# Layer 0 experts on gap-free rows: 131 blocks by index and 20 extra passes in place of 152 padded blocks

**Profile.** One profiled execution on the slowest core, in us unless ns is written; L12 is line 12 of the kernel. 1 busy time (PEld: TensorE's weight loads), 2 busy tenths in 40 slices (PEclk: granted clock), 3 DMA queues, 4 the chain that ended last, 5 costly groups with the idle time before them and its releaser, 6 DMA issues. The chain is left out here.

```text
span 2052.1 us, 47209 instructions
## 1 busy us (share of the span) xinstructions
PE 1704.3 (83%) x14383; PEld 1487.0 (72%) x14383; DVE 1117.6 (54%) x3547; ACT 875.4 (43%) x1800; POOL 790.7 (39%) x840
## 2 busy tenths in 40 slices
PE   5888419999999999999999597888866409999990
PEld 3555319999999999999999364555655408888880
DVE  2788816666656665666565693776577701222214
ACT  2655314444444444444444384555411104444440
POOL 6888741111111111111111352333278744554550
PEclk9989759999999999999999798998866559999995
DMA  5333231221222222222221474222111027666647
GB/s 131 111 104 101 67 91 47 54 59 47 54 55 50 58 52 49 61 49 49 61 49 34 130 277 150 84 85 83 29 41 39 16 67 217 182 173 164 167 124 252
DMA packets 227940, 190.61 MB, mean 93 GB/s; under 512 B 27428, under 2 KB 197447, under 8 KB 225779
## 3 DMA queue, kind: packets, MB, share of 16 engines
q1 hardware_dynamic: 198880, 147.16, 26.6%
q0 software_dynamic: 20224, 32.04, 5.1%
q10 hardware_dynamic: 8594, 8.40, 1.2%
HBM read 112.60 MB, written 85.24 MB: 96 GB/s over the span
## 5 line engine op out<-in xcount | busy, mean ns | idle before, releaser
L1048 POOL DMA_INDIRECT YT<-e_y_t,e_place x152 | 148.5, 977 | 698.2 <-DVE e_y_t L1175 681.5
L1065 PE MATMUL ps<-e_xT,e_w1s 128*128 128x128 f32 x2432 | 323.1, 276 | 0.4 <-ACT e_xT L1124 0.4
L1071 PE MATMUL ps<-e_xT,e_w3s 128*128 128x128 f32 x2432 | 322.2, 276 | 0.0
L1087 PE MATMUL ps<-w,e_g_t 128*128 x2432 | 321.3, 275 | 0.0
L1117 ACT ACTIVATE e_gate_t<-ps 128x512 f32<-128x512 f32 x304 | 181.5, 597 | 285.0 <-PE ps L1065 285.0
L1065 PEld LDWEIGHTS ps<-e_xT,e_w1s 128*128 128x128 f32 x2432 | 297.7, 193 | 0.6 <-ACT e_xT L1124 0.6
L1071 PEld LDWEIGHTS ps<-e_xT,e_w3s 128*128 128x128 f32 x2432 | 297.0, 193 | 0.0
L1087 PEld LDWEIGHTS ps<-w,e_g_t 128*128 128x128 f32 x2432 | 295.7, 192 | 0.2 <-issue 0.2
L1161 DVE TENSOR_TENSOR e_g_t<-e_gate_t,ps 128x512 f32<-128x512 f32 x304 | 209.2, 688 | 105.6 <-PE ps L1071 103.6
L2147 POOL DMA_INDIRECT YT<-i_y_t,i_place x160 | 155.4, 971 | 177.9 <-DVE i_y_t L2205 87.4
L1143 DVE COPY e_w3s<-w 128x512 f32 x304 | 130.1, 428 | 165.8 <-issue 165.1
(11 more groups left out here) (275 smaller groups left out, 2659.5 us busy)
## 6 DMA issues: line engine op xcount, KB each, us to landing
i_w<-in_L_ffn_W SPq DMA_DIRECT2D x64, 512.0 KB
f_bd<-BD SPq DMA_DIRECT2D x128, 128.0 KB, 2.7
BD<-d_pos SPq DMA_DIRECT2D x15, 1024.0 KB, 4.9
XS<-filler SPq DMA_DIRECT2D x38, 325.0 KB, 4.5
w<-in_L_ffn_W SPq DMA_DIRECT2D x48, 256.0 KB
e_x<-XS SPq DMA_DIRECT2D x152, 70.0 KB
YT<-filler SPq DMA_DIRECT2D x38, 256.0 KB, 4.4
i_x<-XS SPq DMA_DIRECT2D x64, 130.0 KB
```

The costliest lines, as they stand in the source:

```text
L1048: nc.gpsimd.indirect_dma_start(out=YT0, out_offset=bass.IndirectOffsetOnAxis(ap=place[:, n % RING:n % RING + 1], axis=0), in_=y[:, n % RIN ...
L1065: last = nc.tensor.matmul(p1[p][:, bass.ts(c, P)], w1s[:, p, bass.ts(c, P)], xT[:, m % 2, :], start=True, stop=True)
L1071: last = nc.tensor.matmul(p3[p][:, bass.ts(c, P)], w3s[:, p, bass.ts(c, P)], xT[:, m % 2, :], start=True, stop=True)
L1087: last = nc.tensor.matmul(py[p][:, 0:D], g[:, p, c, :], w2[:, bass.ds(e, 1), c, :].rearrange("p o d -> p (o d)"), start=(c == 0), stop=(c ...
```

**Starting point.**

| | before |
|---|---|
| median of three runs | 2054.99 us (2050.05 to 2057.49) |
| profiled execution, time / span | 2053.76 us / 2052.1 us |
| TensorE (PE) busy, whole span | 1704.3 us, 83% |
| VectorE (DVE) busy | 1117.6 us, 54% |
| ScalarE (ACT) busy | 875.4 us, 43% |
| GpSimd (POOL) busy | 790.7 us, 39% |
| expert stage, first expert matmul to last weighted result | 300.06 to 1134.9 us |
| scatter of y to YT0, from issue to landing (median of 152) | 2.2 us |

**Reference program.**

```python
def _routing_weights(xf, Wr, br, Wgate, bgate):
    ...  # top 2 groups of 4, top 2 experts of 4 in each; the second is dropped where the sum is over 0.9
    return (w_group[:, :, None] * w_exp * SCALE).reshape(N, E)
...
out = jnp.zeros_like(xf)
for e in range(E):
    h = jax.nn.silu(xf @ W1[e]) * (xf @ W3[e])        # D = 128, H = 512
    out = out + tw[:, e:e + 1] * (h @ W2[e])
```

**Patch.** The padding between the classes of a group is gone: only a group is padded to whole blocks, 131 in all. A block is now fetched by GpSimd with an indirect DMA over a list of row numbers, `source`, that VectorE computes at the end of the attention stage. The six pairs of a group are reordered so that from one class to the next one expert stays, and a block is run with the two experts of the class of its first row. Rows of a later class in the same block miss an expert; five extra single-expert passes for each group, 20 in all, take the blocks in which a class turns. Their rows are gathered from the middle of the stage on into `rest`, their W1 and W3 are read straight from the resident weights, and the rows of YT0 that they add to are read back into `had` two passes ahead, added, and scattered again. The down projection goes round three PSUM banks instead of two. A row carries 16 shares, one for each expert, in place of two for each group, so that a block reads its group and both experts from the table for its tags. SyncE keeps only the fills, 32 of each buffer in place of 38.

```diff
-BLOCKS0 = TOKENS * PICKS0 // P + G0 * EPG0 * (EPG0 - 1) // 2
+BLOCKS0 = TOKENS * PICKS0 // P + G0 - 1
...
-ROW0 = D + 3 * G0
-LOW0, HIGH0, DEST0 = D, D + G0, D + 2 * G0
-TABLES0 = 4
+ROW0 = D + E0 + G0
+SHARE0, DEST0 = D, D + E0
+TABLES0 = 3
+PAIRS0 = ((0, 1), (0, 2), (0, 3), (2, 3), (1, 2), (1, 3))
+ADDED0 = (2, 3, 2, 1, 3)
+FIRST0 = (0, 0, 2, 1, 4)
+TURNS = MATES - 1
+SEAMS0 = G0 * TURNS
+EDGES = MATES + 1
+WORKS = BLOCKS0 + SEAMS0
...
+                V.tensor_tensor(worth[:], by_group[:, :, :, 1:], bc(gain[:], 1, [P, 2, SUPER, G0]),
+                                ALU.mult).then_inc(s["r_worth"], 1)
+                dve.wait_ge(s["r_worth"], done(u))
+                for a in range(2):
+                    last = V.tensor_tensor(spread[:, a], pick[:, a, :, 1:, :], bc(worth[:, a], 3, [P, SUPER, G0, EPG0]),
+                                           ALU.mult)
+                last.then_inc(s["r_spread"], 1)
+                dve.wait_ge(s["r_spread"], done(u))
+                V.tensor_tensor(column(SHARE0, E0), spread[:, 0].rearrange("p i g e -> p i (g e)"),
+                                spread[:, 1].rearrange("p i g e -> p i (g e)"), ALU.add).then_inc(s["r_high"], 1)
+                dve.wait_ge(s["r_high"], done(u))
...
+            def seams():
+                def step(ins, k):
+                    ins.then_inc(s["t_seam"], 1)
+                    dve.wait_ge(s["t_seam"], k)
+                step(V.tensor_tensor(offset[:].rearrange("p (g m) -> p g m", g=G0), base[:], edge[:], ALU.subtract), 1)
+                V.tensor_copy(jump[:, 0:1], offset[:, 0:1])
+                V.tensor_tensor(jump[:, 1:], offset[:, 1:], offset[:, 0:G0 * EDGES - 1], ALU.subtract)
+                turn = edge[:, :, 1:MATES]
...
+                step(V.tensor_scalar(virtual[:, BLOCKS0:].rearrange("p (k g) -> p g k", g=G0), at_block[:], end, lane[:],
+                                     ALU.add, ALU.add), 11)
+                flat_edge = edge[:].rearrange("p g m -> p (g m)")
+                half = G0 * EDGES // 2
+                for part in range(2):
+                    for c in range(half):
+                        last = V.tensor_scalar(reached[:, c, :], virtual[:], flat_edge[:, part * half + c:part * half + c + 1],
+                                               jump[:, part * half + c:part * half + c + 1], ALU.is_ge, ALU.mult)
+                    last.then_inc(s["t_reached"], 1)
+                    dve.wait_ge(s["t_reached"], 2 * part + 1)
+                    V.tensor_reduce(line[:, part], reached[:].rearrange("p c o -> p o c"), AX.X,
+                                    ALU.add).then_inc(s["t_reached"], 1)
+                    dve.wait_ge(s["t_reached"], 2 * part + 2)
+                V.tensor_tensor(line[:, 0], line[:, 0], line[:, 1], ALU.add).then_inc(s["t_reached"], 1)
+                dve.wait_ge(s["t_reached"], 5)
+                V.tensor_tensor(source[:], line[:, 0], virtual[:], ALU.add).then_inc(s["t_source"], 1)
...
-    UNITS = BLOCKS0 * PER
+    MAIN = BLOCKS0 * PER
+    UNITS = MAIN + SEAMS0
+    FIRST_REST = BLOCKS0 // 2
+    LED = BLOCKS0 - 8
+    ALONE = TILES
...
+        def block(v):
+            return v // PER if v < MAIN else BLOCKS0 + v - MAIN
+        def last_unit(n):
+            return PER * n + PER - 1 if n < BLOCKS0 else MAIN + n - BLOCKS0
+        def opens(v):
+            return v >= MAIN or v % PER == 0
+        def seam(n):
+            k, of = divmod(n - BLOCKS0, G0)
+            return of, of * EPG0 + ADDED0[k]
         def planned(eng, n, k, top):
             return eng.value_load(plan[0:1, n % P, k, n // P:n // P + 1], min_val=0, max_val=top)
         def expert(eng, v):
-            return planned(eng, v // PER, 2 + v % PER, E0 - 1)
+            return planned(eng, v // PER, 1 + v % PER, E0 - 1)
         @blk.sync
         def _(sp):
-            for n in range(BLOCKS0):
-                row = planned(sp, n, 0, ROWS0 - P)
-                reuse(sp, s["e_pT"], n, RING)
-                reuse(sp, s["e_tags"], n, RING)
-                sp.dma_start(x[:, n % RING, :], XS0[bass.ds(row, P), :]).then_inc(landed[n % RING], 16)
-                if n % RING == RING - 1:
-                    i = n // RING
-                    for buffer, rows, width in ((XS1, FILL_X, ROW), (YT1, FILL_Y, D)):
-                        sp.dma_start(buffer[i * rows:(i + 1) * rows, :].rearrange("(p a) r -> p a r", p=P),
-                                     bc(filler[:, 0:width], 1, [P, rows // P, width])).then_inc(s["e_filled"], 16)
+            for i in range(FILLS):
+                sp.wait_ge(s["e_pT"], done(4 * i))
+                for buffer, rows, width in ((XS1, FILL_X, ROW), (YT1, FILL_Y, D)):
+                    sp.dma_start(buffer[i * rows:(i + 1) * rows, :].rearrange("(p a) r -> p a r", p=P),
+                                 bc(filler[:, 0:width], 1, [P, rows // P, width])).then_inc(s["e_filled"], 16)
...
-            for n in range(BLOCKS0):
-                pool.wait_ge(s["e_y"], PER * done(n))
+            def fetch(n):
+                reuse(pool, s["e_pT"], n, RING)
+                reuse(pool, s["e_tags"], n, RING)
+                nc.gpsimd.indirect_dma_start(
+                    out=x[:, n % RING, :].bitcast(I32), out_offset=None, in_=XS0.bitcast(I32),
+                    in_offset=bass.IndirectOffsetOnAxis(ap=source[:, n:n + 1], axis=0)).then_inc(landed[n % RING], 16)
+            def rest_of(k):
+                n = BLOCKS0 + k
+                nc.gpsimd.indirect_dma_start(
+                    out=rest[:, k, :].bitcast(I32), out_offset=None, in_=XS0.bitcast(I32),
+                    in_offset=bass.IndirectOffsetOnAxis(ap=source[:, n:n + 1], axis=0)).then_inc(s["e_rest"], 16)
+            def landed_to(last):
+                for n in range(last - RING, last):
+                    pool.wait_ge(out[n % RING], 16 * (n // RING + 1))
+            def earlier(k):
+                nc.gpsimd.indirect_dma_start(
+                    out=had[:, k % RING, :].bitcast(I32), out_offset=None, in_=YT0.bitcast(I32),
+                    in_offset=bass.IndirectOffsetOnAxis(ap=places[:, k:k + 1], axis=0), bounds_check=TOKENS * PICKS0 - 1,
+                    oob_is_err=False).then_inc(had_in[k % RING], 16)
+            def added(k):
+                n = BLOCKS0 + k
+                pool.wait_ge(s["e_y"], done(MAIN + k))
+                nc.gpsimd.indirect_dma_start(
+                    out=YT0, out_offset=bass.IndirectOffsetOnAxis(ap=places[:, k:k + 1], axis=0),
+                    in_=y[:, n % RING, :], in_offset=None, bounds_check=TOKENS * PICKS0 - 1,
+                    oob_is_err=False).then_inc(out[n % RING], 16)
+            def scatter(n):
+                pool.wait_ge(s["e_y"], done(last_unit(n)))
                 nc.gpsimd.indirect_dma_start(
                     out=YT0, out_offset=bass.IndirectOffsetOnAxis(ap=place[:, n % RING:n % RING + 1], axis=0),
                     in_=y[:, n % RING, :], in_offset=None, bounds_check=TOKENS * PICKS0 - 1,
                     oob_is_err=False).then_inc(out[n % RING], 16)
-            for r in range(RING):
-                pool.wait_ge(out[r], 16 * (BLOCKS0 // RING))
+            nc.gpsimd.memset(had[:], 0.0).then_inc(s["e_clean"], 1)
+            pool.wait_ge(s["e_clean"], 1)
+            for n in range(-RING + 1, BLOCKS0):
+                if n + RING - 1 < BLOCKS0:
+                    fetch(n + RING - 1)
+                if 0 <= n - FIRST_REST < SEAMS0:
+                    rest_of(n - FIRST_REST)
+                if n == LED:
+                    landed_to(ALONE)
+                    pool.wait_ge(s["e_places"], 1)
+                    earlier(0)
+                if n >= 0:
+                    scatter(n)
+            landed_to(BLOCKS0)
+            for k in range(1, G0):
+                earlier(k)
+            for k in range(SEAMS0):
+                if G0 <= k + 2 < SEAMS0:
+                    pool.wait_ge(out[(BLOCKS0 + k + 2 - G0) % RING], 16 * ((BLOCKS0 + k + 2 - G0) // RING + 1))
+                    pool.wait_ge(s["e_y"], done(MAIN + k + 2 - RING))
+                    earlier(k + 2)
+                added(k)
+            landed_to(WORKS)
...
             def up(v):
-                p, m = v % 2, v // PER
-                pe.wait_ge(s["e_xT"], done(m))
-                pe.wait_ge(s["e_w1s"], done(v))
+                p, n = v % 2, block(v)
+                pe.wait_ge(s["e_xT"], done(n))
                 reuse(pe, s["e_gate"], v, 2)
+                if v < MAIN:
+                    pe.wait_ge(s["e_w1s"], done(v))
                 for c in range(CH):
-                    last = nc.tensor.matmul(p1[p][:, bass.ts(c, P)], w1s[:, p, bass.ts(c, P)], xT[:, m % 2, :],
-                                            start=True, stop=True)
+                    of = w1s[:, p, bass.ts(c, P)] if v < MAIN else w1[:, seam(n)[1], bass.ts(c, P)]
+                    last = nc.tensor.matmul(p1[p][:, bass.ts(c, P)], of, xT[:, n % 2, :], start=True, stop=True)
```

(149 more changed lines are left out.)

103 lines of the change are left out of this document (55 added, 48 removed).

**Forecast.** The prediction took TensorE to set the pace in the expert stage, with VectorE as the risk. From 2055 us it took off 59 for fewer units and added 3 for start and end and 7 for VectorE: 2006 us, range 1990 to 2042.

**Effect.** Faster: a run takes 2.8% less time than it did.

| | before | after |
|---|---|---|
| median, us | 2056.24 (2050.05 to 2061.74, 4 runs) | 2000.86 (1998.88 to 2005.25, 4 runs) |
| ratio after / before | | 0.9723, 95% interval 0.9684 to 0.9761 |
| profiled execution, time / span | 2053.76 / 2052.1 us | 2000.44 / 1998.7 us |
| first expert matmul | 300.06 us | 296.76 us |
| last scatter of the expert stage goes out | 1135.65 us | 1079.84 us |

The kernel is 55.4 us faster in the medians. In the two traces it is 53.4 us: 3.3 us come from an expert stage that starts earlier, 52.5 us from the stage itself, and 2.4 us are lost behind it. In the six traces of this document the stretch behind the stage took 914.1 to 929.3 us, so those 2.4 us can't be put down to the change.

The account below looks back on a forecast made before the run.

Parts of the forecast that it names:

- 22 units of 2.69 us and one transposition give back 59 us: Expert stage on TensorE: 282 units in place of 304 and one transposition of 0.11 us less save 59 us, all on the path.
- The index arithmetic, estimated at 20 us: VectorE before the expert stage: about 20 us of index work, while VectorE is idle after 260 us and GpSimd scatters until 290 us.
- VectorE ends up at its edge through two more table reads for each block, 7 us: Expert blocks: two more reads take up to 0.8 us against 0.69 us slack; 13 us or nothing lost, 7 us taken.
- The strongest way to a slower kernel: Expert blocks: reads costing 1.4 us make VectorE's period 6.2 us, 93 us more, kernel about 2092 us; chance of slower 0.06.
- GpSimd stays idle enough: Expert stage: GpSimd's gathers double its 148 us in the loop and still leave it idle.
- the way round of a scatter and a read back (four units): Seam part: one scatter and one read back of about 3.2 us each come round once in four units, 11 us.
- Start and end cost 3 us: Start and end were put at some 3 us of added time.

**Why the prediction was right, and where it was not.**

The forecast was 2006 us, within 1990 to 2042, and the kernel took 2000.86 us in place of 2056.24. The main cause is the number of units (one expert on one block of 128 rows): 282 in place of 304, in a stage in which TensorE sets the pace. With the last 11 blocks of the old kernel left out, which also makes 282 units, the kernel took 1998.27 us, and the expert stage 774.6 in place of 835.6 us; the full change brought the stage to 783.1 us. Some luck is in the closeness of the total: 3 us were added for start and end where the start gave 3.3 us back, and the single passes, which were given no cost, took some 3 us.

- *22 units of 2.69 us and one transposition give back 59 us.* Right. TensorE was busy for 714.57 of 715 us at full clock in the new loop as well, and the same 22 units, with 11 transpositions, were worth 61.0 us when they were taken away alone.
- *The index arithmetic, estimated at 20 us, lies beside GpSimd's scatters.* Right: it ran from 257.07 to 279.18 us, and the last scatter went out at 284.91 us.
- *VectorE ends up at its edge through two more table reads for each block, 7 us.* The size was right: with one read in place of three the stage was 5.8 us shorter, 777.3 in place of 783.1 us. The account behind it was not, so the closeness is in part luck. Two reads were put at up to 0.8 us, with a slack of 0.69 us. They take 1.24 us (idle time ahead of the tags 1.65 in place of 0.41 us in a block). Against that, the read ahead of the next W3 copy, 0.4 us before, now runs unseen under waiting work, and the wait of 0.69 us was used up. So the usual block still takes 5.47 us, and the loss does not come as 0.1 us in each block. It falls on 25 blocks between 305 and 1015 us whose pair of units takes over 5.5 us, 4.6 us in all, in 23 of which VectorE's stream has a pause of about 0.35 us with nothing awaited. The reads took the slack; the pauses then show. The kernel before has the same pauses and no late pair. Long reads are not what made the units late: with reads of up to 951 ns the kernel before had no late pair, and in the changed kernel such reads lie ahead of the W3 copy, under other work. The queue's own rows of the changed kernel show the spread of the reads:

```profile
L1141 DVEq TENSOR_LOAD <-plan x655: 297/306/924, 292.5 to 1016.4; - x164
L1141 DVEq FUSED_REGOPS  x655: 183/190/212, 293.1 to 1016.8; - x164
```

  Here is a late pair in which the tags came after 2.08 us and TensorE's next product began 0.1 us late. Its three reads took 390, 305 and 300 ns, 0.08 us more than usual together; the rest is a pause ahead of the third read:

```profile
L1141 DVEq TENSOR_LOAD <-plan x3: 300/305/390, 426.0 to 427.6; - x3
```

```profile
428.35 0.29 DVE L1336 COPY e_share<-e_x 128x1 f32 x2 [2.08 <-issue]
...
428.74 0.69 DVE L1354 TENSOR_TENSOR e_g_t<-e_gate_t,ps 128x512 f32<-128x512 f32 x1
...
429.57 1.15 PE L1270 MATMUL ps<-w,e_g_t 128*128 x8
```

  The busy share of TensorE shows none of this (714.57 of 715 us). One late pair, the longest, is a stop of TensorE itself, and what makes the pauses stays open.

- *The strongest way to a slower kernel, VectorE setting the period if two more reads cost 1.4 us.* The mechanism is real and lies two reads away: with five reads in place of three the kernel took 2165.24 us in its one run, 1.18 us more for each block, and TensorE waited for VectorE's product.
- *GpSimd stays idle enough.* Right for the blocks, wrong for the 20 single passes. The forecast looked at the way round of a scatter and a read back (four units) and not at the time of issuing them. Each pass takes one read back and one scatter of GpSimd, 1.05 + 0.30 + 1.00 + 0.30 = 2.65 us of a unit of 2.79 us. GpSimd started them late, behind the landing of the last block, and could gain only 0.14 us in a unit:

```profile
1074.61 0.99 POOL L1190 DMA_INDIRECT YT<-e_y_t,e_places_t  x1 [0.30 <-DMA YT<-e_y_t,e_places_t]
...
1075.91 1.04 POOL L1181 DMA_INDIRECT e_had<-YT,e_places_t  x1 [0.30 <-issue]
...
1078.56 0.98 POOL L1190 DMA_INDIRECT YT<-e_y_t,e_places_t  x1 [0.30 <-issue]
1078.57 0.35 DVE L1378 SCALAR_TENSOR_TENSOR e_y_t<-ps,e_rest_t,e_had 128x128 f32<-128x128 f32 x1 [2.31 <-DMA e_had<-YT,e_places_t]
```

  VectorE waits 2.31 us for the last row read back, and the last scatter goes out 3.42 us behind TensorE's last matmul in place of 1.16 us. With ten transpositions of 0.11 us more than in the old loop of 141 blocks, this makes about 3.4 us. The second unit starts 0.5 us sooner behind the first than in the old loop (3.29 in place of 3.79 us, in the trace with one read), which leaves 2.9 us; measured are 2.7 us between the stage with one read (777.3 us) and that old loop (774.6 us).
- *Start and end cost 3 us.* The sign was wrong for the start: the stage started 3.3 us earlier. The fill of spare rows at the very start shrank from 25 blocks to 5, 1750 to 370 KB, and the first token rows were there at 11.04 in place of 17.95 us. The full diff has the smaller fill, and the profile before showed the first statistics waiting for the DMA until 17.95 us, but only the expert stage was looked at. With the fill put back to 962 KB the first token rows came 3.4 us later, the attention stage's first scatter 3.7 us later and its last 6.4 us later; what adds the last 2.7 us is open. The end of the expert stage did cost 2.3 us, as above.

The Trainium skill bears on some of these. The Trainium skill's page "Advanced Engine Details and Errata", section Sequencer Loop, says that an engine instruction is pushed into a queue, while a control instruction is executed by the sequencer's own code. The trace agrees in that the read ahead of the W3 copy cost 0.41 us where the engine had nothing queued and nothing where it had. The Trainium skill's page "DMA: Bandwidth & Descriptors", section Latency and other measured facts, gives about 600 ns as the floor of a `tensor_load`; here the load alone took 306 ns by the median, below that floor, and the measurement decides; 0.62 us is what a read with its register arithmetic (1.24 us for two) left VectorE idle. The same page of the Trainium skill, section Issuing engines are not separate DMA queues, says that DMAs started by the scalar, sync or gpsimd engine run on the same 16 DMA engines and interleave. The lookups issued by GpSimd agree with it: the first token rows were there at 11.04, 14.44 and 17.95 us with fills issued by SyncE of 370, 962 and 1750 KB.

**What to carry to other kernels.**

Where one engine is full and every unit costs the same, count the units that are left out: that carried this forecast, and it can be tried by leaving them out of the old kernel. An engine beside it has to be counted in its whole period, reads of registers from memory included, since the price of such reads jumps once the slack is gone (5.8 us for the first pair of reads, 154.6 us for the second). Slack also hides short pauses in an engine's stream, so look for those before blaming the slowest instruction. And read the diff for what it does to the first 20 us and to the issue time of the engine that starts the transfers, even if the change is said to be about another stage.

**What was not expected of the hardware.**

- A read of a table entry into a register takes VectorE's sequencer 0.31 us by the median and up to 0.92 us, with 0.19 us for the arithmetic behind it, and shows as 0.62 us where nothing is queued.
- VectorE's stream has pauses of about 0.35 us in which it waits for nothing that the profile shows, in the kernel before too. They cost nothing while the engine had slack, and made 23 pairs of units late when it had none.
- TensorE's granted clock in one and the same stage, layer 1's attention, was 0.90 of full speed in one run and 0.85 in another, and the stage took 236 or 248 us. A difference of 5 us elsewhere can't be seen in the time of a kernel that has such a stage; it can in the stretches of its trace.
- An indirect DMA takes GpSimd 1.0 us to issue and 0.30 us pass before the next one, so a pass with two of them took 2.65 us of GpSimd, nearly the whole of a unit of 2.79 us.
